# An adaLN transformer block: ScalarE scales the first chunk of the second modulation, wk is taken by output blocks, adapter rows are stacked and sent in 6 transfers, the ffn gate moves from the weights to the output tiles

## The chip, the cores and the metric

The kernel runs on one core of a Trainium2 chip. The core has a matrix engine (PE, TensorE), three engines for element-wise work (DVE is VectorE, ACT is ScalarE, POOL is GpSimd), and SP (SyncE), on whose queue every transfer of this kernel is issued. Each engine follows its own list of instructions in the order in which they are written, and the lists meet at semaphores. PE multiplies out of SBUF into PSUM, which has 8 banks of 128 partitions by 512 floats; DVE and ACT empty the banks. The metric is the device time of one execution in microseconds. The time before is 201.45 us, the median of 2 runs (201.33 to 201.57).

## The reference

There are 1024 tokens (8 tiles of 128 rows, two halves of 4 tiles) with 512 features. What is computed, cut to what matters:

```
mod = silu(c) @ wmod                      # 512 -> 6 x 512
sa, ca, ga, sb, cb, gb = mod
ga, gb = sign(.) * max(abs(.), 0.25)      # for each of the two gates
h = layernorm(x) * (1 + ca) + sa
x = x + ga * attention(h)                 # 32 heads of 16; each token attends over its own 32 heads
h = layernorm(x) * (1 + cb) + sb
base  = h @ kernel + bias
A_eff = gate . lora_A ;  B_eff = gate . lora_B        # one adapter (rank 32) for each of 8 groups of rows
delta = (h A_eff^T) B_eff^T + (h A_shared^T) B_shared^T
x = x + gb * (base + delta)
```

The attention's q, k and v come from `h @ w.T + b`. Scores are taken between the heads of one token, so that there is no sum over tokens.

## The kernel before, in words

Nothing here is scheduled by a planner: each engine's program is written out by hand, and a table (`bank_plan`) says which PSUM bank each use gets, in turn over 8 banks. A use may start when the use 8 places earlier has been emptied, and `emptied` counts how many uses DVE ("v") or ACT ("a") have emptied, in the table's order.

Products of projections are split: a float32 operand becomes a rounded "hi" part (fp32r) and the rest "lo", and `split_product` issues three fp32r matmuls (L1014 to L1016: lo by hi, hi by lo, hi by hi).

**The start.** SP issues the loads in this order: x of the first half, four chunks of the first modulation's weights (`wm_attn`), `wk` in 4 chunks, `wq` in 4, x of the second half, nine small bias transfers (`b_col`), the adapter gate, and then four 1 MB chunks of the weights of the other modulations (L349: `wm_sum`, then `wm_next` three times), `wv` and others. Chunk o of `wk` holds the rows of output block o. PE turns x (`h_t`, 16 transposes), makes the modulation columns (`mod_attn`), waits for all four chunks of `wk` (L1047) and turns it by input blocks: bank i of `wk_t` holds input block i of all outputs. DVE takes each bank as hi (L817) and lo (L787). The k product of the first half runs over input blocks c on the outside and output blocks o on the inside (L1050 to L1056), so its first pass needs only the first bank of `wk_t`. Then PE turns `wq` and the second half of x, and makes q of the first half. DVE in the meantime normalises the second half, takes the lo parts of `wq` (L787), scales chunk 0 of the modulation weights by silu(c) (L839) and adds chunks 1 to 3 (L834). PE sums the result over partitions (L1071 with one column, L999 for the two gates) before it goes on with k of the second half. ACT empties k and q banks and adds `b_col` (L564).

**The middle.** Scores, softmax (ACT, POOL, DVE) and context of the first half and of the second follow. After the context of the first half PE turns lora_B and the shared adapters, turns the context back (`ctx_t`), mixes `b_eff`, and makes the context of the second half.

**The adapter rows and the tile loop.** Each output tile j adds adapter rows: `ax_parts` (h2 times A, its hi rows 0:64, its lo rows 64:128; in 64 rows 32 are the tile's own adapter and 32 the shared one) times `b_hi` (128 rows) in L1163, and its hi rows times `b_lo` (64 rows) in L1164. The rows of `b_hi` and `b_lo` are put in place by SP: 2 transfers of `tail_hi` (L412), 16 of `b_raw_hi` (L422), 1 of `tail_lo` (L424) and 8 of `b_raw_lo` (L427). DVE multiplies `b_eff`, the shared rows (`b_tail`) by the gate `gb_bc`; POOL multiplies the 512x512 kernel by it (L513), ACT rounds it to `kern_hi` (L683) and DVE makes `kern_lo` (L961); POOL multiplies the bias (L503). Four banks of `a_eff` are made (L1143) and emptied by ACT to `a_cat` (L527), and then the second layer norm's tiles are turned (`h2_t`). The tile loop on PE, for each j: turn tile j+1 (L1006), `ax` of tile j (L1180, stationary operand of 64 columns), 12 split matmuls of tile j, the two adapter matmuls; for j below 2 also two banks of `ctx_t` of the second half. DVE adds the finished bank to the residual (L981), and after tiles 0 and 1 also the context of the second half (`add_x`, L929), then takes layer norm statistics (L754) and normalises (L773) for tiles 4 to 7. The last tile is cut in two halves of 256 columns. SP sends each tile out (L432).

## Time and profile before

| | |
|---|---|
| time, median of 2 runs | 201.45 us (201.33 to 201.57) |
| the profiled execution's own time | 201.78 us |
| its span in the trace | 200.0 us |
| mean granted PE clock | 0.983 |
| PE busy | 178.6 us (89%) |
| DVE / ACT / POOL busy | 123.1 / 99.5 / 90.2 us |
| share of the span on the chain that ended last | PE 61%, DVE 16%, SP's queue 9%, DMA 8% |

All starts below are microseconds from the span's beginning. A row of the timeline merges instructions of one group: start, length, engine, line, operation, output<-inputs, count, and in brackets how long the engine stood idle before the first and what ended that. A matmul's length is modelled; how far apart two starts lie is the safer number.

### The profile page before, as it was taken

What the parts mean: (1) busy time and instruction counts of PE and PEld (TensorE: products, weight loads), DVE (VectorE), ACT (ScalarE), POOL (GpSimd) and SP (SyncE); (2) the same over time, 40 slices, a digit from 0 to 9 for tenths busy, and PEclk for the clock granted to TensorE, in tenths of its full rate; (3) what the DMA queues carried; (4) which work ended last, traced back from release to release, by engine and by line L of the source; (5) the groups of instructions that cost most, each with busy time, mean ns of one, the idle gap of its engine ahead of it and who ended that gap; (6) DMA issues with size and microseconds to landing.
All of it is one profiled execution on the core that took longest, in us unless ns stands there. A gap on an engine that the chain in (4) does not pass through costs nothing.

```text
span 200.0 us, 3180 instructions
## 1 busy us (share of the span) xinstructions
PE 178.6 (89%) x1242; PEld 145.5 (73%) x1242; DVE 123.1 (62%) x189; ACT 99.5 (50%) x168; POOL 90.2 (45%) x59
## 2 busy tenths in 40 slices
PE   0049999997999999999899999999996899899994
PEld 0049788786588998888798798659874577677773
DVE  3674994895760769750269784999815348872231
ACT  8344619961043894534664867416644034444400
POOL 1001794799400779860079949800496000550000
PEclk9999999999699999999999999999997899999999
DMA  4999999961960195989499379444745611111111
GB/s 140 391 293 269 258 405 421 251 123 42 132 92 0 30 142 66 166 137 110 74 127 290 142 244 157 71 163 88 165 105 123 139 66 57 52 52 54 54 56 52
DMA packets 25696, 29.00 MB, mean 145 GB/s; under 512 B 12336, under 2 KB 16816, under 8 KB 25040
## 3 DMA queue, kind: packets, MB, share of 16 engines
q1 hardware_dynamic: 25680, 28.79, 61.2%
q8 instruction: 10, 0.16, 0.4%
q14 instruction: 6, 0.05, 0.1%
HBM read 17.24 MB, written 2.10 MB: 97 GB/s over the span
## 4 chain that ended last, share of the span: by engine, by line
PE 61%; DVE 16%; SPq 9%; DMA 8%; ACT 2%; issue 2%; DVEq 0%
PE ps L1014 13%; PE ps L1016 12%; PE ps L1015 12%; PE ps L1091 7%; SPq L422 6%; DMA wk_nat<-in_L_attn_wk_dram 5%; PE ps L1006 5%; DVE wm_sum L834 4%; PE ps L1105 4%; PE ps L1180 3%; DVE xres L929 3%; DMA b_lo<-tail_lo 2%; DVE stats L754 2%; DVE xn L773 2%; PE ps L1164 2%
## 5 line engine op out<-in xcount | busy, mean ns | idle before, releaser
L453 POOL MEMSET diag<- 128x2048 f32 x8 | 15.4, 1956 | 17.7 <-PE ps L1006 17.7
L448 POOL TENSOR_TENSOR hT_lo<-h_full,hT_hi 128x512 fp32r<-128x512 f32 x8 | 14.7, 1864 | 18.6 <-ACT hT_hi L556 18.6
L697 ACT ACTIVATE h_full<-ps,modc 128x128 f32<-128x128 f32 x32 | 12.0, 456 | 22.2 <-PE ps L1006 22.1
L477 POOL TENSOR_TENSOR steps<-steps,rmax 128x1024 f32<-128x1024 f32 x8 | 15.4, 1932 | 12.1 <-DVE rmax L874 12.1
L521 POOL TENSOR_TENSOR xres<-xres,bias_bc 128x512 f32<-128x512 f32 x8 | 11.3, 1442 | 20.4 <-DVE xn L773 20.4
L1006 PE MATMUL ps<-ident,x 128*128 128x128 f32 x32 | 5.8, 349 | 13.3 <-ACT x L582 12.7
L491 POOL TENSOR_TENSOR ctx_c<-ctx_c,ga_col 128x512 f32<-128x512 f32 x8 | 10.0, 1275 | 15.8 <-DVE ctx_c L898 15.8
L484 POOL TENSOR_TENSOR steps<-steps,rinv 128x1024 f32<-128x1024 f32 x8 | 15.3, 1919 | 3.8 <-DVE rinv L884 3.8
L564 ACT ACTIVATE k<-ps,b_col 128x512 f32<-128x512 f32 x8 | 9.2, 1182 | 15.4 <-PE ps L1016 15.4
L874 DVE TENSOR_REDUCE rmax<-steps 128x32 f32<-128x1024 f32 x8 | 9.6, 1200 | 11.8 <-ACT steps L527 11.8
L1014 PE MATMUL ps<-kern_lo,h_hi 128*128 128x512 f32 (+1 forms) x36 | 14.7, 410 | 1.8 <-issue 1.8
L1091 PE MATMUL ps<-diag,q 128*64 128x128 f32 x256 | 15.0, 277 | 0.6 <-issue 0.6
L1091 PEld LDWEIGHTS ps<-diag,q 128*64 128x64 f32 x256 | 14.6, 192 | 1.2 <-issue 1.2
L1006 PEld LDWEIGHTS ps<-ident,x 128*128 128x128 f32 x32 | 5.0, 184 | 13.5 <-issue 12.7
L981 DVE TENSOR_TENSOR xres<-ps,xres 128x512 f32<-128x512 f32 (+1 forms) x9 | 5.7, 631 | 15.0 <-PE ps L1164 15.0
L1105 PEld LDWEIGHTS ps<-diag,steps 128*64 128x64 f32 x256 | 13.9, 137 | 1.1 <-issue 1.1
L1105 PE MATMUL ps<-diag,steps 128*64 128x128 f32 x256 | 14.4, 273 | 0.0
L1015 PE MATMUL ps<-kern_hi,h_lo 128*128 128x512 f32 (+1 forms) x36 | 13.9, 387 | 0.0
L1016 PE MATMUL ps<-kern_hi,h_hi 128*128 128x512 f32 (+1 forms) x36 | 13.9, 386 | 0.0
L1014 PE MATMUL ps<-hT_lo,wk_hi 128*128 128x512 f32 x32 | 13.6, 425 | 0.1
L628 ACT ACTIVATE steps<-steps 128x1024 f32<-128x1024 f32 x8 | 8.5, 1067 | 10.0 <-POOL steps L477 10.0
L880 DVE TENSOR_REDUCE rsum<-steps 128x32 f32<-128x1024 f32 x8 | 9.7, 1216 | 5.4 <-ACT steps L628 5.4
(136 smaller groups left out, 456.8 us busy)
## 6 DMA issues: line engine op xcount, KB each, us to landing
wm_next<-in_L_wmod_dram SPq DMA_DIRECT2D x3, 1024.0 KB, 11.7
x<-_attn_hidden_states_dram SPq DMA_DIRECT2D x8, 256.0 KB, 8.1
wm_attn<-in_L_wmod_dram SPq DMA_DIRECT2D x4, 512.0 KB, 7.3
diag<-k SPq DMA_DIRECT2D x16, 128.0 KB, 4.6
q<-q SPq DMA_DIRECT2D x16, 128.0 KB, 5.1
diag<-v SPq DMA_DIRECT2D x8, 256.0 KB, 7.6
xres<-_attn_hidden_states_dram SPq DMA_DIRECT2D x2, 1024.0 KB, 8.5
out_dram<-xres SPq DMA_DIRECT2D x7, 256.0 KB, 2.0
```

Source lines behind the costliest of these rows:

```text
L422: sp.dma_start(b_hi[r0:r0 + rank, b, :].bitcast(F32), b_raw_hi[r, q, :].bitcast(F32)).then_inc(b_eff_in[b], 16)
L448: nc.gpsimd.tensor_tensor(hT_lo[k][:, c], h_full[:, c], hT_hi[k][:, c].bitcast(F32), ALU.subtract).then_inc(h_split, 1)
L453: nc.gpsimd.memset(diag_s[k][:, s, :], 0.0).then_inc(diag_zero, 1)
L477: nc.gpsimd.tensor_tensor(rows, rows, rmax[:, c % 2 * RCH:(c % 2 + 1) * RCH].unsqueeze(2).to_broadcast([P, RCH, H]), ALU.subtract).then_in ...
L484: nc.gpsimd.tensor_tensor(rows, rows, rinv[:, c % 2 * RCH:(c % 2 + 1) * RCH].unsqueeze(2).to_broadcast([P, RCH, H]), ALU.mult).then_inc(no ...
L697: ins = nc.scalar.activation(h2F[:, j % NBH, c, :], bank("h2_t", j)[:, c * P:(c + 1) * P], ACT.Identity, bias=modc[:, 2 * IC + c:2 * IC + ...
L1006: ins = nc.tensor.transpose(dst[0:m, n * k:(n + 1) * k], src, ident[0:k, 0:k])
L1014: nc.tensor.matmul(dst, a_hi, b_lo, start=start, stop=False)
L1015: nc.tensor.matmul(dst, a_lo, b_hi, start=False, stop=False)
L1016: return nc.tensor.matmul(dst, a_hi, b_hi, start=False, stop=stop)
L1091: ins = nc.tensor.matmul(dst[r, n * P:(n + 1) * P].rearrange("p (e c) -> p e c", c=IC), q2_g[:, g], diag_k[k][:, g], start=True, stop=True)
L1105: ins = nc.tensor.matmul(to[r, n], pT_g[k][:, g, r], diag_v[k][:, g, 2 * y:2 * y + 2], start=True, stop=True)
```

## The change

Line numbers in this section's diff are those of its hunks; the rows of order name lines of the program they belong to.

1. SP issues `wm_sum` and the first `wm_next` ahead of `b_col` and the gate, the other two after them. ACT scales `wm_sum` after `deviations(1)`, ahead of the k evacuations. DVE adds chunk 1 ahead of the lo parts of `wq`.
2. `wk` is turned by output blocks, each waiting for its own chunk; the first pass of k waits for block o ahead of each o. DVE also makes the first half's reciprocal and shift ahead of its wait for `wm_attn`.
3. The adapter rows of a tile are stacked as own hi, own lo, shared hi, shared lo (4 x 32 = 128 rows, `b_rows`); `a_cat` holds each A twice, so that `ax` has 128 rows, and both adapter matmuls use 128 rows of `b_rows`, once with the lo and once with the hi part of `ax`. SP sends 6 transfers: 2 of the shared rows ahead of the residual's second half, 4 of 128 partitions each. `gmix` gets another order of columns.
4. The kernel, `b_eff` and the shared rows are no longer multiplied by `gb_bc`. DVE multiplies each finished bank by it (`gated`) and then adds that to the residual; the split of the kernel to `kern_lo` goes from DVE to POOL, and `kern_hi` is made by ACT before the statistics of the second layer norm, with a square root ahead that loads its table.
5. `a_eff` is made after `h2_t(0)`, two banks ahead of `h2_t(1)` and two behind it; ACT copies each of its banks twice.

The diff, cut to its core:

```diff
@@ bank_plan
-    uses += [("a_eff", i, "a") for i in range(IC)]
-    uses += [("h2_t", 0, "a"), ("h2_t", 1, "a")]
+    uses += [("h2_t", 0, "a")]
+    uses += [("a_eff", i, "a") for i in range(2)]
+    uses += [("h2_t", 1, "a")]
+    uses += [("a_eff", i, "a") for i in range(2, IC)]
@@ sync
+            def load_wm(chunks):
+                for c in chunks:
+                    sp.dma_start(([wm_sum] + wm_next)[c], wm[:, c, 2 * hid:6 * hid]).then_inc(wm_rest_in[c], 16)
+
+            load_wm((0, 1))
             for n, bias_row in enumerate((bk, bq)):
...
-            for c, dst in enumerate([wm_sum] + wm_next):
-                sp.dma_start(dst, wm[:, c, 2 * hid:6 * hid]).then_inc(wm_rest_in[c], 16)
+            load_wm((2, 3))
...
+            sp.wait_ge(tail_hi_made, 1)
+            sp.dma_start(b_rows[2 * rank:3 * rank].bitcast(F32), tail_rows(tail_hi)).then_inc(b_tail_in, 16)
+            sp.wait_ge(*emptied("bs_t", 0))
+            sp.dma_start(b_rows[3 * rank:4 * rank].bitcast(F32), tail_rows(tail_lo)).then_inc(b_tail_in, 16)
             sp.wait_ge(v_diag_in[1], 16 * QUAD)
             sp.dma_start(xr[1], x_rows[:, NBH:NB, :]).then_inc(x_again[1], 16)
...
+            for q in range(2):
+                tiles = slice(NG * q, NG * (q + 1))
+                sp.wait_ge(b_hi_made, q + 1)
+                sp.dma_start(b_rows[0:rank, tiles, :].bitcast(F32), b_raw_hi[:, q, :].bitcast(F32)).then_inc(b_eff_in[q], 16)
+                sp.wait_ge(*emptied("b_eff", q))
+                sp.dma_start(b_rows[rank:2 * rank, tiles, :].bitcast(F32), b_raw_lo[:, q, :].bitcast(F32)).then_inc(b_eff_in[q], 16)
@@ gpsimd
-            pool.wait_ge(kern_in, 16)
-            nc.gpsimd.tensor_tensor(chunked(kern_nat), chunked(kern_nat),
-                                    gb_bc[:].unsqueeze(1).to_broadcast([P, IC, hid]),
-                                    ALU.mult).then_inc(kern_scaled, 1)
+            pool.wait_ge(kern_hi_made, 1)
+            nc.gpsimd.tensor_tensor(kern_lo, kern_nat, kern_hi.bitcast(F32), ALU.subtract).then_inc(kern_split, 1)
@@ scalar
             deviations(1, NBH, NB)
+            act.wait_ge(wm_rest_in[0], 16)
+            nc.scalar.activation(wm_sum, wm_sum, ACT.Copy, scale=silu[:, 2 * IC:2 * IC + 1]).then_inc(wm_begun, 1)
             act.wait_ge(b_col_in, 16 * (2 * IC + 1))
...
+            def take_a(i):
+                act.wait_ge(psum_written, written("a_eff", i))
+                src = bank("a_eff", i)[:, 0:NB * rank].rearrange("p (q r l) -> p q l r", q=2, l=NG)
+                for u in range(2):
+                    ins = nc.scalar.activation(a_cat[i].rearrange("p (q l) u r -> p q l u r", q=2)[:, :, :, u],
+                                               src, ACT.Copy)
+                ins.then_inc(act_emptied, 1)
+
             h2_t(0)
             h2_high_part(0)
+            take_a(0)
+            take_a(1)
             h2_t(1)
+            take_a(2)
+            take_a(3)
@@ vector
+            def take_wk(o):
+                dve.wait_ge(psum_written, written("wk_t", o))
+                src = bank("wk_t", o).rearrange("p (i n) -> p i n", i=IC)
+                hi, lo = (t.rearrange("p (i o n) -> p o i n", i=IC, o=IC)[:, o] for t in (wk_hi, wk_lo))
+                nc.vector.tensor_copy(hi, src).then_inc(w_hi_made, 1)
+                weights_taken[0] += 1
+                dve.wait_ge(w_hi_made, weights_taken[0])
+                nc.vector.tensor_tensor(lo, src, hi.bitcast(F32), ALU.subtract).then_inc(dve_emptied, 1)
...
-            for i in range(IC):
-                take_lo("wq_t", i, wq_hi, wq_lo)
-
...
-            dve.wait_ge(wm_rest_in[0], 16)
-            link(nc.vector.tensor_scalar(wm_sum, wm_sum, silu[:, 2 * IC:2 * IC + 1], None, ALU.mult))
-            for c in range(1, IC):
+            dve.wait_ge(wm_begun, 1)
+            add_modulation(1)
+            for i in range(IC):
+                take_lo("wq_t", i, wq_hi, wq_lo)
+            for c in range(2, IC):
                 add_modulation(c)
...
-                        nc.vector.tensor_tensor(dst, bank("out", n)[:, 0:cols.stop - cols.start], dst,
-                                                ALU.add).then_inc(dve_emptied, 1)
+                        part = gated_r[:, n % 2 * hid:n % 2 * hid + cols.stop - cols.start]
+                        nc.vector.tensor_tensor(part, bank("out", n)[:, 0:cols.stop - cols.start], gb_bc[:, cols],
+                                                ALU.mult).then_inc(out_gated, 1)
+                        dve.wait_ge(out_gated, n + 1)
+                        nc.vector.tensor_tensor(dst, part, dst, ALU.add).then_inc(dve_emptied, 1)
@@ tensor
-            pe.wait_ge(wk_in, 16 * IC)
-            weight_t("wk_t", wk_nat, range(IC))
+            for o in range(IC):
+                pe.wait_ge(wk_in[o], 16)
+                transposes("wk_t", o, [wk_nat[:, o, i * P:(i + 1) * P] for i in range(IC)])
 
             for c in range(IC):
                 pe.wait_ge(h_split, c + 1)
-                pe.wait_ge(*emptied("wk_t", c))
                 for o in range(IC):
+                    if c == 0:
+                        pe.wait_ge(*emptied("wk_t", o))
...
-                nc.tensor.matmul(dst, ax_parts[:, t], b_hi[:, j, cols], start=False, stop=False)
-                nc.tensor.matmul(dst, ax_parts[0:2 * rank, t], b_lo[0:2 * rank, j, cols],
+                nc.tensor.matmul(dst, ax_parts[:, lo], b_rows[:, j, cols], start=False, stop=False)
+                nc.tensor.matmul(dst, ax_parts[:, hi], b_rows[:, j, cols],
                                  start=False, stop=True).then_inc(psum_written, 1)
 
             h2_t(0)
+            pe.wait_ge(la_in, 16)
+            a_eff(range(2))
             h2_t(1)
+            a_eff(range(2, IC))
```

SP's queue around the modulation weights, before (`in_L_wmod_dram` are the modulation weights, `b_col` the biases, `bias_bc` holds the gate for a while):

```order
L326 DMA x_51<-in_L_attn_hidden_states_dram 128x512 x4
L342 DMA b_col<-in_L_attn_bk_dram 128x1x1 x4
L342 DMA b_col<-in_L_attn_bq_dram 128x1x1 x4
L345 DMA b_col<-in_L_attn_bv_dram 128x4
L347 DMA bias_bc<-in_L_ffn_gate_dram 128x128
L349 DMA wm_sum<-in_L_wmod_dram 128x2048
L349 DMA wm_next_76<-in_L_wmod_dram 128x2048
L349 DMA wm_next_77<-in_L_wmod_dram 128x2048
```

The same place of the change:

```order
L331 DMA x_51<-in_L_attn_hidden_states_dram 128x512 x4
L347 DMA wm_sum<-in_L_wmod_dram 128x2048
L347 DMA wm_next_75<-in_L_wmod_dram 128x2048
L352 DMA b_col<-in_L_attn_bk_dram 128x1x1 x4
L352 DMA b_col<-in_L_attn_bq_dram 128x1x1 x4
L355 DMA b_col<-in_L_attn_bv_dram 128x4
L357 DMA bias_bc<-in_L_ffn_gate_dram 128x128
L347 DMA wm_next_76<-in_L_wmod_dram 128x2048
```

Two transfers of 1 MB now stand ahead of the ten small ones.

ACT between the context of the first half and the tile loop, before (`b_t` is lora_B turned, L527 with `a_cat` empties `a_eff`, L697 is the second layer norm's tile):

```order
L527 ACTIVATE b_t<-ps 128x512 x4
L666 ACTIVATE a_cat<-ps 128x32x32
L672 ACTIVATE tail_hi<-ga_bc 32x512
L544 ACT_TABLE_LOAD
L544 ACTIVATE std<-mv,eps 128x2 x2
L677 ACTIVATE b_raw_hi<-b_raw 128x512 x2
L648 ACTIVATE ctx_c<-ps,half_mask 128x4x64 x4
L683 ACTIVATE kern_hi<-kern_nat 128x2048
L648 ACTIVATE ctx_c<-ps,half_mask 128x4x64 x4
L527 ACTIVATE a_cat<-ps 128x8x32 x4
L697 ACTIVATE h_full<-ps,modc 128x128 x4
L709 ACTIVATE h_hi<-h_full 128x512
```

The same place of the change:

```order
L667 ACTIVATE tail_hi<-ps 32x512
L671 ACTIVATE kern_hi<-kern_nat 128x2048
L673 ACT_TABLE_LOAD
L673 ACTIVATE root<-eps 128x1
L676 ACTIVATE a_cat_98<-ps 128x8x64 x2
L676 ACTIVATE a_cat_99<-ps 128x8x64 x2
L542 ACTIVATE std<-mv,eps 128x2 x2
L684 ACTIVATE b_raw_hi<-ps 128x512 x2
L648 ACTIVATE ctx_c<-ps,half_mask 128x4x64 x8
L698 ACTIVATE h_full<-ps,modc 128x128 x4
L710 ACTIVATE h_hi<-h_full 128x512
L718 ACTIVATE a_cat_98<-ps 128x8x32 x4
```

`kern_hi` went ahead of the statistics (`std`), the shared rows of `a_cat` (L676) became four copies behind it, and the copies of `a_eff` (L718) went behind the first tile's `h_hi`: these four and four more behind the second tile.

DVE in the tile loop of the change, tile 1 (`h_lo` is the split of the next tile, L943 is `add_x`):

```order
L974 TENSOR_TENSOR ax_parts<-ps,ax_parts 128x128
L949 TENSOR_TENSOR h_lo<-h_full,h_hi 128x512
L988 TENSOR_TENSOR gated<-ps,gb_bc 128x512
L991 TENSOR_TENSOR xres_83<-gated,xres_83 128x512
L943 TENSOR_TENSOR xres_84<-ps,xres_84 128x4x128 x2
L768 BN_STATS stats<-xres_84 128x6 x2
L771 BN_AGGR mv<-stats 128x2 x2
```

Where one addition stood before (L981), a product and an addition stand now, ahead of `add_x` and the statistics.

## Rows read from the trace of the kernel before

**Rows 1.** Chain of waits in order of time: start, length, what.

```profile
49.95 2.89 PE ps L999 x4
52.83 0.43 PE ps L1014
...
152.10 4.83 DMA b_lo<-tail_lo
157.29 0.47 PE ps L1163
...
197.43 0.42 DVE xres L981
```

**Rows 2.** Windows: stretch, busy of PE, PEld, DVE, ACT, POOL; PEclk, DMA, GB/s.

```profile
51.00:52.00 1.00, 1.00 (x4) 0.48 (x2) 0.73 (x2) 0.00 (x0) 1.00 (x1) 0.50 1.15 124
153.00:154.00 1.00, 1.00 (x4) 0.71 (x4) 0.65 (x1) 0.00 (x0) 0.10 (x1) 0.50 0.63 125
170.00:171.00 1.00, 0.53 (x2) 0.18 (x1) 0.96 (x3) 0.00 (x0) 0.00 (x0) 1.00 0.00 0
```

**Rows 3.** Timeline of the start, DVE, ACT and PE.

```profile
18.97 0.69 DVE L817 CAST wk_hi<-ps 128x512 fp32r<-128x512 f32 x1 [0.58 <-PE ps L1006]
29.69 2.15 ACT L564 ACTIVATE k<-ps,b_col 128x512 f32<-128x512 f32 x2 [2.21 <-PE ps L1016]
31.48 0.71 PE L1006 MATMUL ps<-ident,wq_nat 128*128 128x128 f32 x5
35.35 0.66 PE L1006 MATMUL ps<-ident,x 128*128 128x128 f32 x4 [0.65 <-ACT k L564]
48.00 1.95 PE L1071 MATMUL ps<-ones,wm_sum 128*128 128x1 f32 x16 [1.08 <-DVE wm_sum L834]
```

**Rows 4.** Line L349's own answer: durations, first and last start; landing in us.

```profile
L349 SPq DMA_DIRECT2D wm_next<-in_L_wmod_dram x3: 433/740/1270, 22.0 to 23.8; - x3
DMA to landing us min/median/max: 7.1/10.7/12.9
```

**Rows 5.** DMA issues of 22.0 to 22.45: what, KB each, us to landing.

```profile
wm_next<-in_L_wmod_dram SPq DMA_DIRECT2D x1, 1024.0 KB, 9.7
```

**Rows 6.** Timeline ahead of tile 0: POOL, PE, ACT, DVE.

```profile
124.44 4.59 POOL L513 TENSOR_TENSOR kern_nat<-kern_nat,gb_bc 128x2048 f32<-128x2048 f32 x1
140.54 7.17 PE L1143 MATMUL ps<-gmix,la_nat 128*128 128x256 f32 x32
144.30 0.38 ACT L527 ACTIVATE a_cat<-ps 128x256 f32<-128x256 f32 x1 [1.20 <-PE ps L1143]
148.85 1.39 PE L1180 MATMUL ps<-h_full,a_cat 128*64 128x128 f32 x8 [0.26 <-ACT h_full L697]
150.45 1.50 DVE L935 TENSOR_TENSOR h_lo<-h_full,h_hi 128x512 fp32r<-128x512 f32 x1 [4.52 <-ACT h_hi L709]
```

**Rows 7.** Timeline of tile 4, PE and its weight loads (PEld).

```profile
177.04 0.85 PEld L1180 LDWEIGHTS ps<-h_full,a_cat 128*64 128x64 f32 x8 [0.17 <-issue]
178.06 0.19 PEld L1014 LDWEIGHTS ps<-kern_lo,h_hi 128*128 128x128 f32 x1 [0.17 <-issue]
180.94 0.40 PE L1163 MATMUL ps<-b_hi,ax_parts 128*128 128x512 f32 x1
181.27 0.18 PEld L1164 LDWEIGHTS ps<-b_lo,ax_parts 64*128 64x128 f32 x1 [0.37 <-issue]
181.70 0.42 PEld L1006 LDWEIGHTS ps<-ident,xn 128*128 128x128 f32 x4 [0.25 <-issue]
```

**Rows 8.** Timeline, the end of tile 1 and the turn of tile 4.

```profile
164.47 0.69 DVE L981 TENSOR_TENSOR xres<-ps,xres 128x512 f32<-128x512 f32 x1 [1.81 <-PE ps L1164]
171.23 0.66 PE L1006 MATMUL ps<-ident,xn 128*128 128x128 f32 x4 [0.70 <-DVE xn L773]
```

**Rows 9.** Timeline, ACT empties a bank: written in one run, and strided.

```profile
44.24 0.69 ACT L564 ACTIVATE q<-ps,b_col 128x512 f32<-128x512 f32 x1 [1.54 <-PE ps L1016]
58.94 1.17 ACT L564 ACTIVATE k<-ps,b_col 128x512 f32<-128x512 f32 x1 [1.47 <-PE ps L1016]
```

More of the change, by code:

```diff
@@ L250, in adaln_block @@
         b_tail_in = sem("b_tail_in")
-        b_eff_in = [sem(f"b_eff_in{b}") for b in range(NB)]
+        b_eff_in = [sem(f"b_eff_in{q}") for q in range(2)]
         out_sent = sem("out_sent")
@@ L681, in _ @@
                 ctx_low_part(s)
-            act.wait_ge(kern_scaled, 1)
-            nc.scalar.activation(kern_hi, kern_nat, ACT.Copy).then_inc(kern_hi_made, 1)
             for s in range(NSH + 4, 2 * NSH):
                 ctx_low_part(s)
-            for i in range(IC):
-                empty("a_eff", i, a_cat[:, i, :, 0:rank],
-                      bank("a_eff", i)[:, 0:NB * rank].rearrange("p (b r) -> p b r", b=NB))
             def h2_t(j):
@@ L939, in to_xn2 @@
                 return xn2[:, j % NBH, :]
-            add_x(0, range(NCT))
+            add_x(0, range(2))
+            add_x(0, range(2, NCT))
             dve.wait_ge(*emptied("ctx_t", NCT - 1))
@@ L1138, in _, with a_eff @@
             context(1)
-            pe.wait_ge(la_in, 16)
-            for i in range(IC):
-                dst = take("a_eff", i)
-                for c in range(IC):
-                    ins = nc.tensor.matmul(dst[:, 0:NB * rank], la_nat[:, c, i * P:(i + 1) * P], gmix[:, c, :],
-                                           start=(c == 0), stop=(c == IC - 1))
-                ins.then_inc(psum_written, 1)
+            def a_eff(chunks):
+                for i in chunks:
+                    dst = take("a_eff", i)
+                    for c in range(IC):
+                        ins = nc.tensor.matmul(dst[:, 0:NB * rank], la_nat[:, c, i * P:(i + 1) * P], gmix[:, c, :],
+                                               start=(c == 0), stop=(c == IC - 1))
+                    ins.then_inc(psum_written, 1)
             def h2_t(j):
```

154 lines of the change are left out of this document (63 added, 91 removed).

## The prediction

> **What bounds the kernel now.** I read the chain of waits first, then the granted clock where the chain runs slowly, then the timeline around each of the two places where PE stands empty. Most of the chain is PE, so a gain has to come from a place where PE waits, runs at half clock or carries more than it must. There are three.
>
> At 48.0 PE waits 1.08 us for DVE's last sum of the modulation weights [rows 3]. The two gates behind it then take 2.89 us for four passes of 512 columns, and the first three matmuls of k stand 0.43 apart [rows 1]: the granted clock is 0.50, that is 1.2 GHz [rows 2]. Full speed shows in tile 4: 12 matmuls from 178.06 to 180.94 [rows 7] are 0.24 apart with the first's start-up, 0.23 without.
>
> At tile 0 the chain goes through SP and a transfer, `b_lo<-tail_lo`, issued at 152.10 and landed 4.83 later; the first adapter matmul starts at 157.29 [rows 1]. PE was empty before tile 0 as well, and tile 0 itself runs at clock 0.50 [rows 2].
>
> From tile 3 on PE is the chain: a tile takes 181.70 - (177.04 - 0.58) = 5.24 us, where 0.58 is the turn of the next tile. In it the weight loads show stalls [rows 7].
>
> **The change, step by step** (plus is time gained). The sum is made against the profiled execution, 201.78 us, which is 0.33 above the median of the runs.
>
> *The sum on DVE.* DVE has the scaling of chunk 0 less, and one sum lies ahead of the splits of `wq`. After the splits two sums are left, some 6.6 us at 3.3 each, which end some 4 us before q does. The wait of 1.08 goes: **+1.08**. ACT pays about 1.9 us for the scaling while it waits for `b_col` (next step). What is late next is PE's own q.
>
> *The clock at the gates.* Without the empty microsecond I take the clock as staying at 2.4 GHz through the 16 one-column matmuls. The gates then take 4 x 0.43 = 1.72 instead of 2.89, and three matmuls 0.23 instead of 0.43: 1.17 + 0.60 = **+1.77**. The far end is 0, if those one-column matmuls alone lower it.
>
> *`b_col` behind 2 MB.* ACT may not empty the first k bank before all nine `b_col` transfers are there. Before, it started at 29.69 and waited for PE alone [rows 3]. Now the first two chunks lie ahead of `b_col`; the second of them landed at 22.0 + 9.7 = 31.7 before [rows 4, 5], with the same bytes ahead. So `b_col` comes near 31.7, and the chain k0, k1, k2, k3 on ACT, at whose end PE's last turn of x waits (0.65 us at 35.35 [rows 3]), shifts by 2.0: **-2.0**. The ends: not at all (what k's own step leaves, -0.8), or as late as the last chunk, 23.8 + 12.9 = 36.7 [rows 4], -7.0. I take 31.7, since the transfers ahead are then the same. The gate lands there too, and DVE, behind it, starts its first sum near 32.6; the `wq` splits still follow ACT's roundings, so that costs nothing more.
>
> *`wk` by output blocks.* The first pass of k now needs all four banks, where it needed one. A bank costs DVE two operations of 0.69 [rows 3]. The earlier shift lets ACT and PE turn x some 1.8 us sooner, but the modulation still waits for its last chunk, so DVE's first cast comes about 1 us sooner, near 18.0. Four banks end at 18.0 + 5.5 = 23.5; then 39 of the 48 matmuls are left, 8.9 us: 32.4 against 31.48 before [rows 3], 0.8 to 0.9 late. The first bank that ACT needs is done at 30.4, under the wait for `b_col`: **0**. If that cover is gone it costs 0.8.
>
> *The transfers and tile 0.* The six transfers are issued by about 137.5; with the 4.83 us of a 512 KB one [rows 1] they land near 143 and nobody waits. `kern_lo` moves to POOL at about the 4.59 us of L513 [rows 6], from 127 on, done by 132. What is late next is `a_cat`: the four `a_eff` banks (7.17) and two turns keep PE from 140.54 to about 148.6, as before, 148.85 less its wait of 0.26 [rows 6]; then ACT copies the last bank twice, 2 x 0.38 [rows 6], to 149.4; `ax` takes about 0.95 and 12 matmuls 2.88: the adapter matmul at 153.2 instead of 157.29, **+4.1**. The copies' reads are strided in PSUM, which no row shows; strided writes cost 1.17 against 0.69 [rows 9]. At that price ACT has eight copies and two turns back to back, and +3.35 is left. I take 0.38, the same writes from the same banks. DVE pays 0.7 for the tail ahead of `add_x`, and PE has the context of the second half to do meanwhile: 0.
>
> *PE in the tiles.* The 64-row L1164 starts its load 0.37 late and the next load starts 0.25 late; from L1163 to the next turn is 0.76 [rows 7], where two full-height matmuls take 0.46: 0.30 a tile. Entering and leaving the 64-column `ax` shows 0.17 twice [rows 7], less some 0.10 for eight wider loads: 0.24. Together 0.54 a tile. Tile 0 gains 0.30, tile 1 0.54, tile 2 nothing (it waits, next step), tiles 3 to 6 4 x 0.54, tile 7 with its two halves 0.24 + 2 x 0.24 = 0.72: 0.30 + 0.54 + 2.16 + 0.72 = **+3.7**. The range reaches down to the page's reading below.
>
> The Trainium skill, "TensorE: Matmul & The Clock Gate", LDWEIGHTS, says that a load's time goes by its columns and that the row count does not matter; by it alone the 0.30 parts would be nothing and the sum 2.4 us smaller. The rows speak against that sum, though 0.18 against 0.19 for the load itself agrees. The Trainium skill, "TensorEngine Tiling (Array Packing)", Key Properties, says that changing the tiling mode drains the engine, which fits the stalls.
>
> *The gate on DVE.* A product and an addition for each tile instead of an addition: 0.69 [rows 8] plus a wait on itself of about 0.04. Where two SBUF reads meet POOL at work the same shape took 1.50 [rows 6]. At one place it is on the path: from the end of tile 1 DVE adds, adds the context, takes statistics, normalises, and PE turns tile 4 after standing empty 0.70 [rows 8]: **-0.73**.
>
> *The clock at tile 3.* That empty stretch grows to 0.70 + 0.73 + 0.54 = 2.0 us. After 1.8 empty us before tile 0 the clock fell [rows 2]; with 0.70 it stayed at 1.00 [rows 2]. I take a fall of about 3.2 us at half rate: **-1.6**. If it stays, DVE is about 0.4 late in tiles 3 and 4 each (-0.8 instead).
>
> *The end.* The last half tile takes one more operation of 0.42 [rows 1] and the wait: **-0.46**.
>
> Sum: 1.08 + 1.77 - 2.0 + 4.1 + 3.7 - 0.73 - 1.6 - 0.46 = 5.86. 201.78 - 5.9 = 195.9 profiled; by the median 195.6.
>
> **The rivals.**
> - *The clock stays at tile 3, or `b_col` is early.* For it: the empty stretch lies in dense work, without the short matmuls that surrounded the other two falls. +0.8 and up to +1.2: 193.6 to 194.8.
> - *The start gives nothing.* For it: the 16 one-column matmuls remain, and ACT's later k leaves PE empty about 1.4 us before the last turn of x, twice the 0.65 of before. A fall costs 1.77 at the gates or 1.6 at q: 197.3 with one, 199.0 with both.
> - *Tile 0 still waits.* Slow copies (0.75) and a clock that falls over the 0.8 us of wait (1.6): 198.0. Against: PE is dense up to 148.6.
> - *Height costs nothing.* The 0.30 belongs to the change from fp32r to float32 and not to the 64 rows: 198.0. The page on LDWEIGHTS above reads like this. Against: from the last full-height matmul of k to the turns of `wq` only 0.23 pass (31.25 to 31.48 [rows 3]).
> - *Slower.* In the first pass of k PE is empty half of the time for four microseconds. If the clock falls there and stays at 1.2 GHz through all 48 matmuls, that costs 48 x 0.20 = 9.6, of which the late `b_col` hides about 1.2: 195.6 + 8.4 = 204.0. It decides from some 36 matmuls at half rate on. Against: falls so far lasted about 3 us and followed a fully empty microsecond.
> - *The transfers still end last*: they would have to land ten microseconds late.
>
> **How the numbers follow.** Chances: the forecast 0.45, the better case 0.17, the start 0.23, tile 0 0.06, height 0.04, slower 0.04, the transfers 0.01. 195.6 is the forecast's. From 193.6 (better case, both terms) to 198.9 (the start, nearly both falls, and tile 0 and height at 198.0) about 0.83 is held. Two per cent of 201.45 is 4.0 us, about what a measurement tells from no change: faster means below 197.4. The forecast, the better case and a quarter of the start's rival lie there: 0.68. Slower than 205.5 takes the slower rival with one of the start's falls (204.0 + 1.7): 0.04. The rest, 0.28, is within.
>
> **What would show it.** In the changed profile: PE's wait for `wm_sum` gone and the clock 1.00 at the gates; ACT's first k bank near 31.7 released by a transfer; tile 0's first adapter matmul near 152 (153.2 less the start's 0.85) with no transfer on the chain; about 4.7 us a tile from tile 4 on; PE empty about 2 us before tile 4's turn. Wrong would be: `b_col` landing before 29, the last k evacuation much later than 37.4, a tile still of 5.2 us, a clock of 0.50 at other places than tile 3.

## The result and the profile after

The changed kernel takes 193.44 us (median of 11 runs) where the kernel before took 205.37 (10 runs, the two of before among them): 0.952 of the time, interval 0.944 to 0.961. A second comparison gave 193.35 (6 runs) against 201.65 (11): 0.960, interval 0.957 to 0.964. Of the 201.45 from which the forecast started that is 191.8 and 193.4. The ratios compare fast runs alone, so that they don't follow from the two medians of before, 205.37 and 201.65, and one run of the changed kernel, at 616.98, has no part in its ratio. The profiled execution took 190.99 with a span of 189.2, 10.8 less than before, where 5.9 had been forecast.

The page of the changed kernel: span, busy time by engine, and the granted clock in 40 slices.

```profile
span 189.2 us, 3168 instructions
...
PE 170.2 (90%) x1242; PEld 143.5 (76%) x1242; DVE 120.5 (64%) x193; ACT 104.4 (55%) x177; POOL 87.4 (46%) x59
...
PEclk9999999999999999999999999999999999999998
```

No slice below 9 is left but the last, where PE has ended. In its chain of waits (start, length, what) stand, in place of [rows 1]:

```profile
21.84 7.78 DMA b_col<-in_L_attn_bv_dram
29.64 2.17 ACT k L562 x2
...
48.15 1.82 PE ps L1008 x4
49.97 0.23 PE ps L1023
...
144.92 0.67 ACT a_cat L718 x2
145.63 1.16 PE ps L1196 x8
...
149.56 0.24 PE ps L1176
...
186.59 0.42 DVE xres L991
```

The gates take 1.82 instead of 2.89, and k's matmuls behind them 0.23 instead of 0.43. No transfer stands ahead of tile 0, but one, `b_col`, stands at the start, as forecast; it landed at 21.84 + 7.78 = 29.62 and not near 31.7. The windows show the clock at the gates and behind tile 4's turn, against [rows 2]:

```profile
48.10:50.00 1.90, 1.90 (x6) 0.94 (x6) 0.97 (x4) 0.00 (x0) 0.00 (x0) 1.00 0.66 159
...
163.10:164.00 0.90, 0.90 (x8) 0.90 (x9) 0.90 (x2) 0.20 (x1) 0.88 (x1) 1.00 0.00 0
```

The timeline gives the places that [rows 3, 6, 7, 8] show of before (in brackets the empty time ahead of an instruction, and what ended it):

```profile
10.76 3.49 PE L1015 MATMUL ps<-ident,x 128*128 128x128 f32 x16 [10.76 <-ACT x L580]
...
16.46 0.69 DVE L789 CAST wk_hi<-ps 128x512 fp32r<-128x512 f32 x1 [0.27 <-PE ps L1015]
...
29.64 2.17 ACT L562 ACTIVATE k<-ps,b_col 128x512 f32<-128x512 f32 x2 [2.77 <-DMA b_col<-in_L_attn_bv_dram]
...
34.89 0.65 PE L1015 MATMUL ps<-ident,x 128*128 128x128 f32 x4 [0.78 <-ACT k L562]
...
46.31 1.84 PE L1082 MATMUL ps<-ones,wm_sum 128*128 128x1 f32 x16
...
144.92 0.66 ACT L718 ACTIVATE a_cat<-ps 128x256 f32<-128x256 f32 x2 [1.07 <-PE ps L1155]
145.63 1.16 PE L1196 MATMUL ps<-h_full,a_cat 128*128 128x128 f32 x8 [0.75 <-ACT a_cat L718]
...
149.40 0.40 PE L1176 MATMUL ps<-b_rows,ax_parts 128*128 128x512 f32 x1
...
160.84 0.50 PE L1176 MATMUL ps<-b_rows,ax_parts 128*128 128x512 f32 x1 [0.32 <-DVE ax_parts L974]
...
163.10 0.66 PE L1015 MATMUL ps<-ident,xn 128*128 128x128 f32 x4 [1.54 <-DVE xn L779]
...
172.34 0.58 PEld L1015 LDWEIGHTS ps<-ident,xn 128*128 128x128 f32 x4
...
176.42 0.19 PEld L1176 LDWEIGHTS ps<-b_rows,ax_parts 128*128 128x128 f32 x1
176.65 0.19 PEld L1177 LDWEIGHTS ps<-b_rows,ax_parts 128*128 128x128 f32 x1
176.89 0.59 PEld L1015 LDWEIGHTS ps<-ident,xn 128*128 128x128 f32 x4
```

The modulation (46.31) follows q with no wait. Tile 0's adapter starts at 149.40 with no wait of its own. From the load of one tile's turn (172.34) to the next (176.89) pass 4.55, where a tile took 5.24. The stretch in which PE is empty ahead of tile 4 has grown from 0.70: 0.32 for `ax_parts`, which DVE reaches late, and 1.54 for the normalised tile.

By the starts of PE's stages in the two timelines, with what the forecast had for each (plus is gained):

| from ... to | before | after | gained | forecast |
|---|---|---|---|---|
| start to q's first matmul | 35.76 | 35.30 | +0.46 | -2.0 |
| to the modulation | 12.24 | 11.01 | +1.23 | +1.08 |
| to the scores | 18.03 | 16.28 | +1.75 | +1.77 |
| to the second context | 67.38 | 67.15 | +0.23 | 0 |
| to tile 0's adapter matmul | 23.88 | 19.66 | +4.22 | +4.1 |
| to the end of tile 1's output | 7.00 | 5.95 | +1.05 | +0.84 |
| to the turn of tile 4 | 6.94 | 7.75 | -0.81 | -0.73 - 1.6 |
| to tile 7's first matmul | 20.96 | 18.61 | +2.35 | +2.16 |
| to the end | 7.81 | 7.49 | +0.32 | +0.26 |

Two rows hold 4.0 of the 4.9 that were missed: the start (2.5) and the turn of tile 4 (1.5). The other 0.9 is spread over the rest, 0.2 at most in a row.

### The profile page after: what moved, and what is told of

Read it like the earlier page. It is cut to its first block, busy times and chain, and to the rows that moved or that the text cites. A ratio compares the mean times of both kernels' runs of the same rounds, so it can differ in the third digit from the quotient of the medians.

```text
span 189.2 us, 3168 instructions
## 1 busy us (share of the span) xinstructions
PE 170.2 (90%) x1242; PEld 143.5 (76%) x1242; DVE 120.5 (64%) x193; ACT 104.4 (55%) x177; POOL 87.4 (46%) x59
## 4 chain that ended last, share of the span: by engine, by line
PE 75%; SPq 10%; DMA 4%; ACT 3%; DVE 3%; issue 2%; DVEq 0%
PE ps L1023 13%; PE ps L1025 13%; PE ps L1024 13%; PE ps L1102 8%; PE ps L1116 8%; PE ps L1015 6%; SPq L352 4%; DMA b_col<-in_L_attn_bv_dram 4%; PE ps L1155 4%; PE ps L1146 4%; PE ps L1196 3%; ACT k L562 2%; SPq L331 2%; SPq L338 1%; SPq L341 1%
## 5 line engine op out<-in xcount | busy, mean ns | idle before, releaser
L452 POOL MEMSET diag<- 128x2048 f32 x8 | 14.3, 1820 | 20.3 <-PE ps L1015 20.2
L519 POOL TENSOR_TENSOR xres<-xres,bias_bc 128x512 f32<-128x512 f32 x8 | 12.3, 1560 | 21.2 <-DVE xn L779 21.2
L447 POOL TENSOR_TENSOR hT_lo<-h_full,hT_hi 128x512 fp32r<-128x512 f32 x8 | 12.0, 1526 | 16.5 <-ACT hT_hi L554 16.5
L1015 PE MATMUL ps<-ident,x 128*128 128x128 f32 x32 | 5.6, 343 | 11.5 <-ACT x L580 10.8
L1023 PE MATMUL ps<-kern_lo,h_hi 128*128 128x512 f32 (+1 forms) x36 | 14.0, 388 | 0.0
L1015 PEld LDWEIGHTS ps<-ident,x 128*128 128x128 f32 x32 | 5.0, 184 | 11.7 <-issue 10.7
L1025 PE MATMUL ps<-kern_hi,h_hi 128*128 128x512 f32 (+1 forms) x36 | 13.3, 369 | 0.0
L1024 PE MATMUL ps<-kern_hi,h_lo 128*128 128x512 f32 (+1 forms) x36 | 13.2, 366 | 0.0
L568 ACT ACTIVATE v<-ps,b_col 128x512 f32<-128x512 f32 x8 | 9.3, 1196 | 6.6 <-PE ps L1025 6.6
## 6 DMA issues: line engine op xcount, KB each, us to landing
xres<-_attn_hidden_states_dram SPq DMA_DIRECT2D x2, 1024.0 KB, 10.8
```

Source lines behind the costliest of these rows:

```text
L447: nc.gpsimd.tensor_tensor(hT_lo[k][:, c], h_full[:, c], hT_hi[k][:, c].bitcast(F32), ALU.subtract).then_inc(h_split, 1)
L452: nc.gpsimd.memset(diag_s[k][:, s, :], 0.0).then_inc(diag_zero, 1)
L519: nc.gpsimd.tensor_tensor(x_j, x_j, bias_bc[:], ALU.add).then_inc(biased, 1)
L1015: ins = nc.tensor.transpose(dst[0:m, n * k:(n + 1) * k], src, ident[0:k, 0:k])
L1023: nc.tensor.matmul(dst, a_hi, b_lo, start=start, stop=False)
L1024: nc.tensor.matmul(dst, a_lo, b_hi, start=False, stop=False)
```

## The experiments

### Both kernels once more

> The kernel before, unchanged, profiled a second time beside the others. Question: how much of the 2.0 us by which the changed kernel's first modulation stood earlier (mod_attn at 14.09 against 16.13) belongs to the change. Theory A (the change): in every profile of the kernel before, mod_attn starts near 16.1, since its small b_col transfers are issued from 12.53 and the last wm_attn chunk lands near 14.5. Theory B (chance): all transfers issued up to 12.4 are the same in both kernels, so where the last chunk lands varies from execution to execution; here mod_attn then starts anywhere from 14 to 18.

> The changed kernel, unchanged, profiled and timed a second time. Theory A: mod_attn again near 14.1, b_col again near 29.6, and the clock 1.00 at tile 3 and 4, about 0.95 of the time of before. Theory B: mod_attn varies by 2 us, and with it the whole start, up to the point where b_col is what ACT waits for (29.6); the executions at a mean clock of 0.991 instead of 0.997 would show a fall of the clock of 2 to 3 us somewhere, the likeliest place being the empty stretch before tile 4's turn.

The kernel before took 206.14 in this execution, the changed one 193.01 to 194.46 in six runs. Neither theory of the start holds as it was put. The turns of x start at 11.73 (before, 12.70 in the first profile) and 10.83 (after, 10.76): the changed kernel is 1 to 2 us earlier there. What moves the start by 2 us from execution to execution is PE's own pace. The timeline of the kernel before, in this second execution:

```profile
15.17 3.41 PE L1044 MATMUL ps<-ones,wm_attn 128*128 128x1 f32 x16
18.44 3.65 PE L1006 MATMUL ps<-ident,wk_nat 128*128 128x128 f32 x16
...
23.18 0.63 PE L1014 MATMUL ps<-hT_lo,wk_hi 128*128 128x512 f32 x1
...
24.44 0.39 PE L1014 MATMUL ps<-hT_lo,wk_hi 128*128 128x512 f32 x1
```

The 16 one-column matmuls take 3.41, where they took 1.84 in the changed kernel's first profile, and k's matmuls 0.63 up to 24.0 and 0.39 after it. PE runs at half rate from its first matmul until near 24; in the first profiles of both kernels it does so until near 14 to 16 only. The PEclk column reads 1.00 all the while in both. Call an execution late where PE comes to its full rate only after 20 us, and early where it does so by 16. The second profile of the changed kernel is late too, with q at 37.40 instead of 35.30; that of before has it at 38.29 instead of 35.76. Like compared with like, the change has q 0.5 to 0.9 earlier in these two pairs. That is not clear of the spread: a third profile with the start of before, the one with the tail first (below), is early and has q at 35.07, and the early profiles of the changed kernel and its variants have it between 35.30 and 36.00.

The second part of the expectation held: the mean clock of this profile is 0.991, and its windows and timeline show where:

```profile
166.00:167.00 1.00, 1.00 (x9) 1.00 (x7) 0.96 (x2) 1.00 (x4) 1.00 (x2) 0.56 0.00 0
...
168.00:169.00 1.00, 1.00 (x4) 0.81 (x3) 0.97 (x5) 0.00 (x0) 0.66 (x1) 0.50 0.62 236
```

```profile
165.24 0.66 PE L1015 MATMUL ps<-ident,xn 128*128 128x128 f32 x4 [1.54 <-DVE xn L779]
...
167.52 0.63 PE L1024 MATMUL ps<-kern_hi,h_lo 128*128 128x512 f32 x1
```

Behind the same 1.54 of empty PE the clock falls to 0.50 (1.2 GHz) for some 3.3 us. From tile 4's turn to the next pass 6.22, where the first profile has 4.62: the fall costs 1.60, the forecast's price.

### The order of the loads

```diff
-            load_wm((0, 1))
             for n, bias_row in enumerate((bk, bq)):
...
-            load_wm((2, 3))
+            load_wm((0, 1, 2, 3))
```

> The changed kernel with b_col and the gate again issued ahead of all four modulation chunks. The forecast held that b_col behind 2 MB costs 2.0 us: then ACT takes k from the moment its bank is full (near 28.5 instead of 29.6), and the time falls by 0.8 (PE's wait for ACT's last k). Rival: the 2 MB use the queues while SP is still issuing the small transfers of b_col, so undoing the order makes everything behind it later: the first chunk lands near 28.7, ACT's scaling ends near 30.7 and only then takes k: k 1.1 us later than in the changed kernel, and the time 0.5 to 1.5 longer.

0.952 of before (0.947 to 0.958), the median 193.35 as with the changed order. ACT's timeline:

```profile
26.87 2.02 ACT L593 ACTIVATE wm_sum<-wm_sum,silu 128x2048 f32<-128x2048 f32 x1 [1.35 <-DMA wm_sum<-in_L_wmod_dram]
29.64 2.14 ACT L561 ACTIVATE k<-ps,b_col 128x512 f32<-128x512 f32 x2 [0.75 <-PE ps L1024]
```

`b_col` is there by 18.3 + 6.6 = 24.9, the first chunk at 19.4 + 7.5 = 26.9, and k starts at 29.64, for PE now. That it starts at 29.64 in the changed kernel too, for `b_col`, is a coincidence: PE's first matmul of k starts at 18.80 here and at 18.26 there. From that matmul to q's first pass 16.93 here and 17.04 in the changed kernel. So the order costs some 0.1 in this pair, and neither the 0.8 nor the 0.5 to 1.5 came. The second price was wrong since the first chunk landed at 26.9 and not at 28.7. In the late profiles of the changed kernel ACT takes k when PE has made it (31.32 in the second one), and `b_col` costs nothing.

What was wrong with the forecast's 31.7 shows in the second profile of the kernel before, SP's issues and one landing:

```profile
20.25 2.27 SPq L349 DMA_DIRECT2D wm_next<-in_L_wmod_dram  x3
...
wm_next<-in_L_wmod_dram SPq DMA_DIRECT2D x1, 1024.0 KB, 9.1
```

The second chunk landed at 20.25 + 9.1 = 29.35, in the profile with the tail first at 20.35 + 10.1 = 30.45, and in the first profile at 31.7, in the same order of loads. The forecast had only the latest of these three landings and took it for a fixed one.

### The sums of the modulation back on DVE

```diff
-            act.wait_ge(wm_rest_in[0], 16)
-            nc.scalar.activation(wm_sum, wm_sum, ACT.Copy, scale=silu[:, 2 * IC:2 * IC + 1]).then_inc(wm_begun, 1)
...
-            dve.wait_ge(wm_begun, 1)
-            add_modulation(1)
             for i in range(IC):
                 take_lo("wq_t", i, wq_hi, wq_lo)
-            for c in range(2, IC):
+            dve.wait_ge(wm_rest_in[0], 16)
+            link(nc.vector.tensor_scalar(wm_sum, wm_sum, silu[:, 2 * IC:2 * IC + 1], None, ALU.mult))
+            for c in range(1, IC):
                 add_modulation(c)
```

> The changed kernel with the scaling of chunk 0 back on DVE and all three sums behind the splits of wq, as before; the load order stays as changed. The forecast's steps: four operations of some 2.3 to 3.3 us from about 36.6 on end near 47 to 48, PE waits about 1.1 us behind q, the clock falls over the gates, and the time grows by 1.08 + 1.77 = 2.9 us at most. Rival 1: the wait comes back but the clock stays: +1.1. Rival 2: DVE without a second reader of SBUF on POOL is fast enough (4 x 2.35 = 9.4 from 36.6 to 46.0): no wait, 0.

The runs took 193.01, and 196.85 to 198.35, the first at a mean clock of 1.000 and the others at 0.973 to 0.983. PE's timeline:

```profile
50.36 1.95 PE L1080 MATMUL ps<-ones,wm_sum 128*128 128x1 f32 x16 [1.09 <-DVE wm_sum L845]
...
54.82 0.63 PE L1022 MATMUL ps<-hT_hi,wk_lo 128*128 128x512 f32 x1
```

The wait is back at 1.09, and from q to the modulation pass 12.25, as before (12.24). Here the clock fell behind the gates, over k; from the modulation to the scores pass 17.99, before 18.03, changed 16.28. In profiles the forecast's two terms are thus shown as cause and size, 1.24 and 1.71. The fall followed that wait in all four profiles that have it (this, the two of before, and the one with the tail first, below); in the ten without it the stage takes 16.28 each time. It is no certainty even so: the execution at 193.01, which was not profiled, had no fall by its mean clock of 1.000, and whether it had the wait is not shown.

### wk by input blocks

```diff
             for o in range(IC):
                 pe.wait_ge(wk_in[o], 16)
-                transposes("wk_t", o, [wk_nat[:, o, i * P:(i + 1) * P] for i in range(IC)])
+            weight_t("wk_t", wk_nat, range(IC))
...
+                pe.wait_ge(*emptied("wk_t", c))
                 for o in range(IC):
-                    if c == 0:
-                        pe.wait_ge(*emptied("wk_t", o))
...
-            for o in range(IC):
-                take_wk(o)
+            for i in range(IC):
+                dve.wait_ge(psum_written, written("wk_t", i))
+                nc.vector.tensor_copy(wk_hi[:, i * BANK:(i + 1) * BANK], bank("wk_t", i)).then_inc(w_hi_made, 1)
+                take_lo("wk_t", i, wk_hi, wk_lo)
```

> The changed kernel with wk again by input blocks (PE turns it once all four chunks have landed, a pass of k waits for one bank of weights instead of four). The forecast put this part at 0: the first pass of k stretched by DVE's splits, hidden under ACT's later start. Expected by it: k(0) starts up to 2 us later where the last chunk lands late, ends within 0.5 of the changed kernel's end, q starts within 0.4. Rival: the early banks are what the start gains by; then q starts 1 us or more later at the same state of the clock. To be read from q's start (35.30 where the clock rises near 14, 37.40 where it rises near 23), not from the time alone.

0.957 of before (0.948 to 0.966), median 193.46; q starts at 35.55 against 35.30. This is the forecast's 0. The cover is the one it named: PE goes on to `wq` at 30.63 instead of 30.88, and ACT takes k from 29.90, when `b_col` is there:

```profile
29.90 2.19 ACT L562 ACTIVATE k<-ps,b_col 128x512 f32<-128x512 f32 x2 [2.54 <-DMA b_col<-in_L_attn_bv_dram]
```

The two profiles are not wholly alike: here the clock fell to 0.50 from 17.2 to 20.7, over the turns of `wk` and k's first matmuls. So the 0 holds for q, which ACT holds back; how much earlier k would be by input blocks without that fall is not shown.

### A 64-row matmul, and a 64-column one

```diff
-                nc.tensor.matmul(dst, ax_parts[:, hi], b_rows[:, j, cols],
+                nc.tensor.matmul(dst, ax_parts[0:2 * rank, hi], b_rows[0:2 * rank, j, cols],
```

> The changed kernel with the second adapter matmul (L1177) on rows 0 to 63 alone; it leaves out the shared adapter's part of that product. By the forecast's reading of the tiles of before, a 64-row matmul between full ones costs 0.30 a tile: a tile from tile 4 on takes 4.85 to 4.9 instead of 4.55 to 4.85, in all some 2 us. Rival (the page on LDWEIGHTS, that a load's time does not depend on its rows): no difference, within 0.3 us in all, and the 0.30 of before belongs to something else.

0.966 of before (0.961 to 0.971), median 195.53. The weight loads of tile 4:

```profile
174.71 0.19 PEld L1176 LDWEIGHTS ps<-b_rows,ax_parts 128*128 128x128 f32 x1
175.19 0.18 PEld L1177 LDWEIGHTS ps<-b_rows,ax_parts 64*128 64x128 f32 x1 [0.29 <-issue]
175.61 0.42 PEld L1015 LDWEIGHTS ps<-ident,xn 128*128 128x128 f32 x4 [0.24 <-issue]
```

The kernel leaves out a part of the product, as said above. The stalls of 0.29 and 0.24 stand where [rows 7] has 0.37 and 0.25. A tile takes 4.91 (170.70 to 175.61), 0.36 more, and from the second context to the end pass 61.7 instead of 59.5. The load itself takes 0.18 as against 0.19, which is what the Trainium skill, "TensorE: Matmul & The Clock Gate", LDWEIGHTS, says of it; the time is lost around the load and not in it.

```diff
-                    ins = nc.tensor.matmul(dst, a_lhs[c][:, j, :], h2F[:, j % NBH, c, :], start=(c == 0),
+                    m = 2 * rank if c == 1 else P
+                    ins = nc.tensor.matmul(dst[0:m], a_lhs[c][:, j, 0:m], h2F[:, j % NBH, c, :], start=(c == 0),
```

> The changed kernel with one of the four pairs of chunks of ax taken with 64 columns of a_cat instead of 128 (rows 64 to 127 of ax lack that chunk's part). By the forecast, entering and leaving the 64-column form costs 0.17 twice, less some 0.02 for the narrower loads: 0.3 a tile, 2.4 in all. Rival: the stall belonged to the 64-row matmul ahead of it: no difference.

0.961 of before (0.953 to 0.969), median 194.49, and 4.91 a tile again (from 170.00 to 174.91 by the first matmul of `ax`): 0.36 for one way in and out. The two forms together, 0.72, are what a tile lost: 5.24 less 4.55 is 0.69, and the forecast had 0.54. It had taken some 0.10 off for wider loads, which the rows don't show. The Trainium skill, "TensorEngine Tiling (Array Packing)", Key Properties, speaks of a drain where the tiling mode changes; both experiments fit that, with 0.36 for a change and back, though no row shows a drain by itself.

### The gate left out

```diff
-                        nc.vector.tensor_tensor(part, bank("out", n)[:, 0:cols.stop - cols.start], gb_bc[:, cols],
-                                                ALU.mult).then_inc(out_gated, 1)
-                        dve.wait_ge(out_gated, n + 1)
+                        part = bank("out", n)[:, 0:cols.stop - cols.start]
                         nc.vector.tensor_tensor(dst, part, dst, ALU.add).then_inc(dve_emptied, 1)
```

> The changed kernel without the product with the gate on the output tiles (the output tile is added ungated). By the forecast PE's empty stretch before tile 4's turn shrinks by 0.73 (1.54 to about 0.8) and the end by 0.46: 1.2 us less, and a fall of the clock behind that stretch is rarer. Rival: DVE's product lies beside POOL's or ACT's work and costs nothing there: below 0.4 in all.

0.946 of before (0.938 to 0.953), median 191.47. From the turn of tile 3 to that of tile 4 pass 6.15 instead of 6.85: 0.70, for 0.73 forecast. From tile 7's first matmul to the end pass 7.07 instead of 7.49: 0.42, for 0.46. PE still waits there:

```profile
164.87 0.66 PE L1012 MATMUL ps<-ident,xn 128*128 128x128 f32 x4 [1.40 <-DVE xn L779]
```

Of the 0.70 some 0.56 is the wait for `ax_parts`, which is gone, with the slower matmuls behind it; the wait of 1.54 shrank by 0.14 only, and not to the 0.8 expected. Without the product 7.05 pass from the end of tile 1's output to this turn (157.82 to 164.87), and in the kernel before it was 6.94. So most of this chain was there before the change, and a faster PE now shows it.

### The transfer that the chain named

```diff
+            sp.wait_ge(b_split, 1)
+            sp.wait_ge(psum_written, written("ctx", 2 * NSH - 1))
+            sp.dma_start(b_lo[shared].bitcast(F32), tail_rows(tail_lo)).then_inc(b_tail_in, 16)
             for b in range(NB):
...
                 for r0 in (0, 2 * rank):
                     sp.dma_start(b_hi[r0:r0 + rank, b, :].bitcast(F32), b_raw_hi[r, q, :].bitcast(F32)).then_inc(b_eff_in[b], 16)
-            sp.wait_ge(psum_written, written("ctx", 2 * NSH - 1))
-            sp.dma_start(b_lo[shared].bitcast(F32), tail_rows(tail_lo)).then_inc(b_tail_in, 16)
-            for b in range(NB):
-                r, q = own_rows(b)
                 sp.dma_start(b_lo[0:rank, b, :].bitcast(F32), b_raw_lo[r, q, :].bitcast(F32)).then_inc(b_eff_in[b], 16)
```

> The kernel before with its 27 row transfers in another order: the lower tail and each tile's own rows first for tile 0, then tile by tile (the wait for the last context pass, which the lower parts need, now stands ahead of all). Question: how much of what the forecast gave to tile 0 (4.1) is the late transfer, which the chain of waits names. Theory A (the chain read as a price): the transfer is what tile 0 waits for, so 2 us or more go. Theory B (the wait is 0.66 in the profile): PE's empty 1.81 ahead of tile 0 (for DVE's second part of the input tile) and the fall of the clock behind it are untouched, and 0.66 goes, at most 1.2.

0.996 of before (0.987 to 1.005). Its timeline at tile 0:

```profile
151.33 0.47 PE L1013 MATMUL ps<-kern_lo,h_hi 128*128 128x512 f32 x1 [1.81 <-issue]
...
153.11 0.63 PE L1013 MATMUL ps<-kern_lo,h_hi 128*128 128x512 f32 x1
...
155.67 0.46 PE L1162 MATMUL ps<-b_hi,ax_parts 128*128 128x512 f32 x1
```

No transfer is waited for, and from the tile's first kernel matmul to its adapter pass 4.34 instead of 5.24: 0.9. The empty 1.81 and the half rate behind it stay. Theory B held: the transfer that the chain named is under a quarter of the 4.2 that tile 0 gained. The rest, some 3.3, is mostly what the rows show as the empty 1.81 and 0.26 and the half rate, which are gone, less the new 0.75. They go with the new order on PE, in which tile 0 is turned ahead of `a_eff`, so that DVE's split (at 150.45 in [rows 6]) is done when tile 0 starts; no run changes that order alone.

### The context turned earlier, PE warmed, and both

The first takes the empty stretch ahead of tile 4 away: PE turns the last context banks ahead of tiles 0 and 1, and DVE adds them and takes the statistics ahead of tile 1's output. (The plan of banks follows the same order.)

```diff
+                if j < 2:
+                    ctx_t(1, (2 * j, 2 * j + 1))
                 if j == 0:
                     pe.wait_ge(*emptied("a_eff", IC - 1))
...
-                if j < 2:
-                    ctx_t(1, (2 * j, 2 * j + 1))
...
+                if j < 2:
+                    add_x(1, (2 * j, 2 * j + 1))
                 dve.wait_ge(ax_hi_made, j + 1)
...
+                if j == 1:
+                    dve.wait_ge(*emptied("ctx_t", 2 * NCT - 1))
+                    layer_norm_stats(4, 6, xr)
```

> The changed kernel with the last four context banks turned and added ahead of tile 0's and tile 1's own matmuls, so that the statistics of tiles 4 and 5 don't stand behind tile 1's output. If the chain tile 1's output, gate, context, statistics, normalising is what leaves PE empty 0.32 + 1.54 ahead of tile 4's turn, both go, and the turns of the first two banks fill the 0.75 in which PE waits for a_cat: 1.9 to 2.6 us less, and no fall of the clock near 166 in any execution. Rival: DVE becomes late elsewhere (four additions of 1.02 each ahead of the splits of tiles 0 to 2): less than 1 us.

0.935 of before (0.925 to 0.946): 188.34 to 188.72 in three of its four runs, all four at a mean clock of 1.000. The profiled one, 191.67, is late at the start. From the second context to the end pass 56.34 instead of 59.46, 3.1 less, where 1.9 to 2.6 had been expected. The window over the old gap, and the turn of tile 4, without a wait:

```profile
160.00:164.00 4.00, 4.00 (x22) 3.12 (x21) 2.94 (x7) 2.12 (x7) 0.21 (x1) 1.00 0.18 68
```

```profile
163.76 0.65 PE L1017 MATMUL ps<-ident,xn 128*128 128x128 f32 x4
```

This version beats both kernels, though the changed one was not timed beside it: the lowest of its runs on record is 190.99. The second edit keeps PE at work ahead of its first task, and the third run has both:

```diff
             pe.wait_ge(ident_made, 1)
+            for _ in range(48):
+                nc.tensor.transpose(bank("h_t", 0)[:, 0:P], ident[:], ident[:])
             pe.wait_ge(xn_ready, NBH - len(XN_ACT))
```

> The changed kernel with 48 turns of the identity on PE ahead of its first work, into a bank that the first work overwrites: PE is empty up to 10.8 otherwise, and its matmuls run at half rate from there until near 14 in some executions and near 23 in others. If what counts is that PE has been at work, the rise comes before 10.8 in every execution: the turns of x take 1.8 instead of 3.4, k's first pass starts near 16.5 in all executions, and the time is 0.5 to 1.0 less than the fast-rising executions (k then waits for b_col and wk), some 3 less than the late ones. Rival: the rise is bound to when the program started and comes near 14 or 23 all the same: no gain.

> Both edits together. If each does what it should, the gains add up: 2 to 3.5 us below the changed kernel's 193.4 median, and the executions spread less, since neither the late rise at the start nor the fall near 166 is left to chance. Rival: one of the two does nothing, and the time is that of the other alone.

0.953 (0.942 to 0.964), median 192.24, and 0.940 (0.931 to 0.949), median 189.19. PE's timeline of the first of them:

```profile
1.67 8.07 PE L1045 MATMUL ps<-ident 128*128 128x128 f32 x48 [1.67 <-POOL ones L440]
10.72 1.94 PE L1015 MATMUL ps<-ident,x 128*128 128x128 f32 x16 [0.98 <-ACT x L580]
14.29 1.95 PE L1055 MATMUL ps<-ones,wm_attn 128*128 128x1 f32 x16 [1.63 <-DVE wm_attn L819]
...
19.21 0.63 PE L1024 MATMUL ps<-hT_hi,wk_lo 128*128 128x512 f32 x1
```

The early rise is there: the turns of x take 1.94 instead of 3.49. But PE then waits 1.63 for DVE's sum of the first modulation, and the clock falls behind that wait; k's first pass runs at 0.63. So PE's work brought the rise here, and the first run's rival (a rise at 14 or 23 all the same) is out, but up to q nothing is won (35.56 against 35.30). In the third run PE is empty for 2.61 behind the added turns, the clock falls from 11.5 to 15, q starts at 36.35, and the gain is the other edit's alone: there the rival held.

## Why the forecast held, and where it fell short

The profiled gain is 10.8, where 5.9 had been forecast, so the sum was little more than half of it. The forecast time of 195.6 and the measured 193.4 are nearer to each other than that, and this is in part luck: the forecast started from the two quickest of the ten runs of before, 201.33 and 201.57, while the medians of the changed kernel also hold late executions and executions with a fall of the clock.

*The sum on DVE and the clock at the gates* were right in cause and size, shown by putting the sums back: 1.24 and 1.71, for 1.08 and 1.77.

*`b_col` behind 2 MB* failed. The step was "the second of them landed at 22.0 + 9.7 = 31.7 before [rows 4, 5], with the same bytes ahead. So `b_col` comes near 31.7". It came at 29.62, and the other order of the loads has q 0.1 sooner behind k's first matmul. The other end that the forecast kept, not at all, is nearly what happened. That end still had 0.8 for k's own step, which did not come either: PE was done with k at 30.88, 0.6 before the 31.48 of before and not 0.9 after it. So the start lost nothing and gained 0.46 in the first pair of profiles, which is within the spread. The 31.7 was one execution's landing: the same chunk landed at 29.35 and 30.45 in two others of that order.

*`wk` by output blocks* at 0 is borne out at q by its experiment. DVE's first cast came at 16.46, earlier than the 18.0 forecast: the last `wm_attn` chunk landed near 12.4 instead of 14.6, as it also did in the second profile of before (12.5), so this is the execution and not the change. `b_col` hid that as well.

*Tile 0* was right in size (4.22 for 4.1) and in what is late next: `a_cat`, at which PE waits 0.75. ACT's strided reads cost 0.33 a copy, nearer to the 0.38 that was taken than to the far end. Of the sum the tail's transfer is 0.9.

*PE in the tiles* was right in cause: each of the two forms costs 0.36 a tile. Their sum was put at 0.54 and is 0.69. The rival that height costs nothing is refuted. (Its price was put at 2.4; the terms of the sum give 2.28.)

*The gate on DVE* is shown by leaving it out: 0.70 and 0.42, for 0.73 and 0.46.

*The clock at tile 3* is the second step that fell short, and not by its price. PE was empty for 0.32 + 1.54, the forecast's "about 2 us", and a fall costs 1.60. But it is no certainty: of the nine profiles that have this stretch (1.3 to 1.5 long in its last part) the clock fell in four. All four are among the six that also have the 0.3 for `ax_parts` ahead of it; in the three without that (a 64-row matmul, a 64-column one, no gate) it never fell. In the first profile of the changed kernel it did not. Nor was DVE 0.4 late in two tiles, as the rival had it, but 0.3 in one (4.85 for tile 4).

So the time landed with the rival in which `b_col` is early and the clock stays, and a little below: 193.4 in both comparisons, with the range's low end at 193.6. The rival had allowed 1.2 for an early `b_col`; the start came out 2.5 better, with k's own step in it.

## What to carry to other kernels

Take a transfer that ends a chain of waits at the length of the wait in front of it (here 0.66), not at its own (4.83), and look at what was empty just ahead of it. A landing that was read from one execution can be 2 us off in the next (29.35 to 31.7 here), so read it in several, and keep "no cost" as a value and not only as an end of the range. An empty PE is priced as the wait plus the fall of the clock that may follow it, and the fall as a chance. Taking the empty stretches away gained 3.1 us here against a profile without a fall, and in four executions none followed.
